# Gating, scan and carry copy of a recurrent layer issued in two halves of four channel blocks

**Trace summary.** One profiled execution on the slowest core, in us unless ns is written; L12 is line 12 of the kernel. 1 busy time (PEld: TensorE's weight loads), 2 busy tenths in 40 slices (PEclk: granted clock), 3 DMA queues, 4 the chain that ended last, 5 costly groups with the idle time before them and its releaser, 6 DMA issues.

```text
span 1255.6 us, 17404 instructions; the slowest of 8 cores (1243.5 to 1255.6 us)
## 1 busy us (share of the span) xinstructions
PE 905.8 (72%) x5760; PEld 551.8 (44%) x5760; DVE 690.4 (55%) x1381; ACT 453.6 (36%) x929; POOL 85.9 (7%) x220
## 2 busy tenths in 40 slices
PE   0212126666666647999998998999899899899774
PEld 0111115555555535554554554455455455365331
DVE  4777756666555345364474473573573573573443
ACT  3444443333333263503703703703703712712102
POOL 0000001111111110000000000000000000000000
PEclk9999997777777769999999999999999999999887
DMA  3333343889886982622662661661571670660760
GB/s 100 103 115 104 103 161 77 207 189 211 191 195 146 225 202 79 239 90 82 221 205 76 217 216 67 213 227 55 215 239 36 219 252 29 212 231 17 247 206 34
DMA packets 37673, 196.25 MB, mean 156 GB/s; under 512 B 5840, under 2 KB 7888, under 8 KB 30416
## 3 DMA queue, kind: packets, MB, share of 16 engines
q0 software_dynamic: 17280, 134.23, 36.4%
q1 hardware_dynamic: 20304, 60.91, 15.3%
HBM read 186.73 MB, written 25.17 MB: 169 GB/s over the span
## 4 chain that ended last, share of the span: by engine, by line
PE 61%; DVE 22%; DMA 7%; issue 5%; ACT 4%; DVEq 0%; SPq 0%; ACTq 0%; POOL 0%; POOLq 0%
PE pb L608 28%; PE pb L501 24%; DMA ebuf<-escr 5%; DVE qwb L271 5%; PE pb L662 5%; DVE sC L267 3%; DVE sC L555 2%; ACT xn_fm L414 2%; PE pb L277 2%; DVE wkT L292 2%; DVE wvT L292 2%; DVE sD L539 2%; DVE sD L549 2%; DVE woT L290 1%; DVE wrT L292 1%
## 5 line engine op out<-in xcount | busy, mean ns | idle before, releaser
L608 PE MATMUL pb<-ebuf,xn_fm 128*128 128x512 bf16 x2048 | 466.9, 389 | 53.2 <-DMA ebuf<-escr 25.4
L608 PEld LDWEIGHTS pb<-ebuf,xn_fm 128*128 128x128 bf16 x2048 | 202.9, 100 | 307.1 <-issue 84.3
L624 DVE SCALAR_TENSOR_TENSOR moe<-pb,ohb,moe 128x512 bf16<-128x512 f32 x224 | 167.8, 749 | 73.3 <-PE pb L608 57.6
L277 PE MATMUL pb<-identb,qwb 128*128 128x128 bf16 x384 | 48.5, 306 | 213.3 <-DVE qwb L271 213.3
L501 PE MATMUL pb<-xn_fm,wkT 128*128 128x256 bf16 x1024 | 134.4, 300 | 7.0 <-ACT xn_fm L414 7.0
L277 PEld LDWEIGHTS pb<-identb,qwb 128*128 128x128 bf16 x384 | 37.1, 137 | 224.6 <-issue 224.6
L501 PEld LDWEIGHTS pb<-xn_fm,wkT 128*128 128x128 bf16 x1024 | 109.0, 107 | 32.4 <-issue 8.9
L501 PE MATMUL pb<-xn_fm,wvT 128*128 128x256 bf16 x1024 | 114.4, 273 | 2.7 <-DVE sC L523 2.7
L501 PEld LDWEIGHTS pb<-xn_fm,wvT 128*128 128x128 bf16 x1024 | 100.1, 98 | 16.1 <-issue 3.0
L257 ACT ACTIVATE sA<-stageQ 128x1024 f32<-128x1024 f32 x48 | 50.7, 1057 | 100.2 <-DVE sC L267 96.3
L523 DVE SCALAR_TENSOR_TENSOR sC<-sB,pb 128x512 f32<-128x512 f32 x64 | 39.7, 682 | 71.7 <-PE pb L501 71.7
(11 more groups left out here) (101 smaller groups left out, 838.0 us busy)
## 6 DMA issues: line engine op xcount, KB each, us to landing
ebuf<-escr POOLq DMA_DIRECT2D x48, 2048.0 KB, 10.3
ebuf<-ewt POOLq DMA_DIRECT2D x64, 256.0 KB, 15.6
escr<-ebuf POOLq DMA_DIRECT2D x8, 2048.0 KB, 8.1
stageQ<-wk SPq DMA_DIRECT2D x16, 512.0 KB, 3.3
stageQ<-wv SPq DMA_DIRECT2D x16, 512.0 KB, 3.4
xb<-xpre SPq DMA_DIRECT2D x16, 512.0 KB, 11.1
xb<-xmain SPq DMA_DIRECT2D x16, 512.0 KB, 13.6
stageQ<-xmain SPq DMA_DIRECT2D x16, 512.0 KB, 12.2
```

The costliest lines, as they stand in the source:

```text
L277: return [e.matmul(bank[:, i2 * 128:(i2 + 1) * 128], qwbf[:, (4 * q + i2) * 128:(4 * q + i2 + 1) * 128], ident[:], start=True, stop=True) ...
L608: ins.append(e.matmul(bank[:, 0:512], xnf[:, kc * ST + j * 128: kc * ST + (j + 1) * 128], kbuf[:, kc * D + nh * 512: kc * D + nh * 512 + 512],
L624: e.scalar_tensor_tensor(dst, bank[:, 0:512], ohcol, src2, ALU.mult, ALU.add)],
```

**Starting point.**

- time, median of 2 runs: 1256.01 us (1253.85 to 1258.17)
- profiled execution: 1255.6 us span (core 7, the slowest; the others 1243.5 to 1252.2)
- TensorE matmuls busy: 905.8 us, 72% of the span
- VectorE busy: 690.4 us, 55%
- ScalarE busy: 453.6 us, 36%
- chain that ended last: TensorE 61%, VectorE 22%, DMA 7%
- TensorE before expert matmuls (L608), idle for: DMA of experts 25.4 us, VectorE L624 24.4 us

**Task.**

```python
xn = layernorm(x)
r = sigmoid(bitlinear(xn, Wr)); k = bitlinear(xn, Wk); v = bitlinear(xn, Wv)
scale  = exp(positions[:, None] * log(clip(sigmoid(decay), 1e-7))[None, :])
scaled = (k * v) / clip(scale, 1e-10)[None]
state  = cumsum(scaled, axis=1) * scale[None]
s = bitlinear(rmsnorm(r * state, ln_w), Wo)
chosen = argmax(einsum('bsh,eh->bse', xn, gate_w))      # one of 8 experts
g = silu(xn + expert_out[chosen])
out = x + s * g
```

**Change tried.** The block behind the Wv projection of a main stage is issued as two groups. The first handles banks p0 and p1 and channel blocks 0 to 3: two multiplies, four scans, four carry copies. The second does the same for p2, p3 and blocks 4 to 7. The instructions and their sizes are as before. The names of the tiles are still whole ones, so the second group's multiplies (which write `sD`) come behind the first group's scans, and its scans (which read `carry` and write `sC`) wait for the first group's copies on ScalarE. The prefix stages return ahead of this block.

```diff
-            op("vector", lambda e: [
-                e.tensor_tensor(sD[:, 2 * i * ST:(2 * i + 2) * ST],
-                                pb[i][:, 0:512],
-                                sC[:, 2 * i * ST:(2 * i + 2) * ST], ALU.mult)
-                for i in range(4)],
-                reads=["p0", "p1", "p2", "p3", "sC"], writes=["sD"])
-            op("vector", lambda e: [
-                e.tensor_tensor_scan(sC[:, c * ST:(c + 1) * ST],
-                                     sD[:, c * ST:(c + 1) * ST], z256[:],
-                                     carry[:, c:c + 1], ALU.add, ALU.add)
-                for c in range(NCH)],
-                reads=["sD", "z256", "carry"], writes=["sC"])
-            op("scalar", lambda e: [
-                e.copy(carry[:, c:c + 1], sC[:, c * ST + ST - 1: c * ST + ST])
-                for c in range(NCH)],
-                reads=["sC"], writes=["carry"])
+            for bk0, c0 in ((0, 0), (2, 4)):
+                op("vector", lambda e, bk0=bk0: [
+                    e.tensor_tensor(sD[:, 2 * i * ST:(2 * i + 2) * ST],
+                                    pb[i][:, 0:512],
+                                    sC[:, 2 * i * ST:(2 * i + 2) * ST], ALU.mult)
+                    for i in range(bk0, bk0 + 2)],
+                    reads=[f"p{bk0}", f"p{bk0 + 1}", "sC"], writes=["sD"])
+                op("vector", lambda e, c0=c0: [
+                    e.tensor_tensor_scan(sC[:, c * ST:(c + 1) * ST],
+                                         sD[:, c * ST:(c + 1) * ST], z256[:],
+                                         carry[:, c:c + 1], ALU.add, ALU.add)
+                    for c in range(c0, c0 + 4)],
+                    reads=["sD", "z256", "carry"], writes=["sC"])
+                op("scalar", lambda e, c0=c0: [
+                    e.copy(carry[:, c:c + 1], sC[:, c * ST + ST - 1: c * ST + ST])
+                    for c in range(c0, c0 + 4)],
+                    reads=["sC"], writes=["carry"])
```

**Effect.** The kernel now needs 0.81% less time.

| | before | after |
|---|---|---|
| time, median | 1257.48 us, 10 runs | 1247.24 us, 11 runs |
| ratio after to before | | 0.9919 (95% interval 0.9895 to 0.9943) |
| profiled execution, slowest core | 1255.6 us | 1243.7 us |
| mean span of the eight cores | 1248.7 us | 1236.5 us |

The kernel is faster by about 10 us. The busy times hardly changed: the page has 690.4 us for VectorE before and 691.2 us after, and 905.8 and 908.8 us for TensorE. What moved is waiting.

A forecast was written before the change was run, and what follows sets the result against it. TensorE's expert matmuls were taken to set the pace in the eight main stages. Gains of 7.3 us in the loop and 2.7 us ahead of it sum to 10 us, 1 us allowed back; predicted 1247 us, range 1242 to 1255.

The forecast's parts named there:

- The mechanism: Block's first half needs only the first two banks, complete about 3.6 us before the others, so it starts in VectorE's idle time.
- Ahead of the loop: Before the first main stage, the next projection can go on over the released first bank: 2.7 us of gain.
- In the loop: Seven stages that prepare a next one: gains of 1.8, 1.3, 0.4, 0.3, 1.3, 0.9 and 1.3, together 7.3 us.
- The idle time of each stage as the limit of its gain: Each of the seven stages gains VectorE's idle time before the multiplies less 0.35 us, at most the 1.82 us wait.
- The two more handoffs between VectorE's groups: In the block, each costs about 0.1 us plus lost overlap of neighbouring instructions; estimated 0.35 us a stage.
- The carry copies on ScalarE hide under the second multiplies: In the block, the first four copies (about 0.45 us) fit under the second multiply pair (1.24 us), with ScalarE idle.
- The early start of the scans: In the block, the first half, scans included, starts in VectorE's idle time; no separate size given.
- Expert loads give little back: Expert loads start when TensorE has finished with a buffer, so they move along with it; 1 us allowed.
- The rival that the evictions and the chain over ScalarE hold the first half back: In the block, idle time is unusable, 0.35 us paid in eight stages: about 1259 us; no separate chance given.

**Why the prediction was right, and which of its terms were off.**

The prediction said 1247 us with 1242 to 1255 as range; the measured time is 1247.24 us, 0.8% less than before. The mechanism held; that the forecast is met to a fraction of a microsecond is luck, as terms of 1 to 2 us were off both ways. The main cause is the early start of the block: VectorE does the first multiplies and scans on banks p0 and p1 while TensorE still fills p2 and p3. That took TensorE's wait of 1.82 us ahead of the eighth expert down to 0 to 1.1 us in six of seven stages (means of the eight cores), and the wait of 2.80 us ahead of the loop to nothing. With the same two groups but the first held back until all four banks were complete, the wait ahead of the eighth expert rose to 2.30 us and the kernel took 1260.84 us, 0.35% more than before.

- **Ahead of the loop: 2.7 us forecast, 2.97 us measured** as the mean of the eight cores. With the split there alone the kernel took 0.9972 of the time before (0.9952 to 0.9992).
- **In the loop: 7.3 us forecast.** The waits shrank by 6.8 us together and the seven stages by 6.6 us in the mean of the cores. The sum holds, its parts do not: forecast for the stages were 1.8, 1.3, 0.4, 0.3, 1.3, 0.9 and 1.3 us, measured are 0.3, 1.5, 1.6, -0.8, 0.9, 1.3 and 1.7. In the first and fourth 2.2 us less came out than the wait that went, in the other five 2.0 us more, for a reason that no run looked for.
- **The idle time of each stage as the limit of its gain.** The prediction took each stage's gain as VectorE's idle time ahead of the block in the trace before, less 0.35 us. But from the second stage on that idle time was what the wait for the store of the first output half had left of it (the stored tile has one name, so VectorE's addition of the second half waits until the first is stored): with the output tile named in halves in the unsplit kernel it was 3.04 or 3.05 us in each of these stages in place of 0.45 to 1.71. And that wait varies, 1.99 us ahead of one block and 4.60 us ahead of another in the same execution of the changed kernel. In the fourth stage that store came so late that TensorE's wait was 3.66 us on the slowest core, and the 32 matmuls behind it took 8.75 us and not 7.07. That this is the store's doing was shown by naming the output tile in halves on top of the change: the seven waits went to 0 and the time to 1235.05 us.
- **The two more handoffs between VectorE's groups: 0.35 us a stage estimated, 0.46 to 0.48 us measured.** The block grew from 7.84 to 8.30 us, and with the first group held back the wait grew from 1.82 to 2.30. Instructions of one piece overlap: eight scans of 0.725 us take 5.25 us. That overlap is lost at a boundary, where the next group waits for the one before to have finished. The Trainium skill, "Perfetto Trace Analysis", in "DVE / Act Engine Instruction (TENSOR_ADD, Activation, etc)", says that the next instruction may begin its prefetch when the one before has finished executing, while the semaphore update of the one before comes only after its writes are acknowledged. The trace agrees as far as it goes: the scans start 0.65 us apart within a piece ((5.25 - 0.725) / 7), but the multiplies and scans of different groups start 0.10 to 0.17 us after the end of the piece before.
- **The carry copies on ScalarE hide under the second multiplies.** That held: they end 0.84 us before those do.
- **The early start of the scans was counted as part of the gain's mechanism and is not needed.** With only the multiplies split the kernel took 0.9939 of the time before (0.9918 to 0.9959), an interval that also holds the 0.9919 of the whole change, and left 5.8 us of waits where the whole change left 6.0. A gain of some 2 us from the early scans is neither shown nor excluded.
- **Expert loads give little back, 1 us allowed.** The term was too small: in the first stage alone they gave back 0.8 us of load wait (2.55 to 3.35), and on four of eight cores 1.7 us more each, 1.6 us in the mean of the cores, since 32 matmuls behind the load took 8.7 us and not 7.07. In the windows of one of them the granted clock was 0.55 and 0.59, then 1.00. The Trainium skill, "TensorE: Matmul & The Clock Gate", in "HAM oscillation — how this bites in real kernels", describes this pattern, in which a wait for data lets the clock gate fall to half rate and the next work starts slow; the trace agrees, with 8.75 us after a wait of 4.35 us, though in other places the full clock followed such a wait.
- **The rival that the evictions and the chain over ScalarE hold the first half back (1259 us)** did not come about. Its handoff cost was real, as the kernel with its first half held back shows, but was paid for by the earlier start.
- **The last stage** became 2.1 us shorter, which was not forecast and is not explained by the change: it has no such block, and in three other kernels whose loop waits did not shrink and whose output tile kept its one name it was 79.0 to 79.6 us against 80.77 before and 78.66 after. A single execution does not settle 2 us there.

**What to carry to other kernels.**

Where an engine waits for a group of banks and has idle time just before, make the first operation wait only for the banks that it reads; splitting that one operation was enough here, as far as runs that vary by some 2 us can tell, and each further boundary cost about 0.23 us on VectorE here (0.46 us for two). Before counting on idle time in a single trace, ask what made it that long: here a store that lands at different times set it, and one shared tile name passed that wait on to TensorE. Once the wait for the last bank was gone, the same renaming that had left the loop's waits untouched in the unsplit kernel (1.82 us in every stage) took them to zero.

**What the runs showed of the hardware.**

Whether TensorE's clock falls after a wait did not follow from the length of that wait. In the kernel before, 32 matmuls behind a wait of 3.54 us in the first stage took 7.07 us, the full clock, as on all eight cores; in the kernel where both groups wait for all banks, a wait of 2.30 us was followed by 8.75 us. From the timeline of core 7 of each, before first:

```profile
502.11 7.07 PE L608 MATMUL pb<-ebuf,xn_fm 128*128 128x512 bf16 x32 [3.54 <-DMA ebuf<-escr]
```

```profile
757.65 8.75 PE L609 MATMUL pb<-ebuf,xn_fm 128*128 128x512 bf16 x32 [2.30 <-DVE moe L625]
```

The same is seen within one kernel. On core 7 of the kernel before, the full clock followed 3.54 us of waiting in the first stage, and in the second stage the third expert took 8.75 us behind 2.48 us:

```profile
594.52 8.75 PE L608 MATMUL pb<-ebuf,xn_fm 128*128 128x512 bf16 x32 [2.48 <-DMA ebuf<-escr]
```

There cores 0 and 7 took 8.75 us for the third expert in each stage from the second to the seventh, behind waits of 2.48 to 4.32 us. The six other cores took 7.07 us behind waits of up to 3.23 us, except for one 8.75 us behind 3.61 us. So a wait's price here is its own length and in some places 1.7 us more, and the change moved which cores and stages pay that. Single stages could not be forecast to better than that.
